# Writing out the engine loops of a binary-weight convolution block, with constant addresses and semaphore values

## The diff under test

The loops of all engines over the images, and the loops of SyncE over loads and stores, become plain Python loops at build time. Each step has its own instructions, with constant addresses and constant semaphore values; `wait_apart` then adds no increment. Because every step now has a number, the branches for "inside a loop" are no longer taken.

```diff
         def image(i):
-            return xs[:, bass.ds(i, 1), :].rearrange("p o n -> p (o n)")
+            return xs[:, i, :]
...
-        def seq(lo, hi, step, loop_lo, loop_hi, eng):
-
-            for t in range(lo, loop_lo):
-                step(t, t % BATCH, t)
-            with eng.Fori(loop_lo // BATCH, loop_hi // BATCH) as b:
-                for j in range(BATCH):
-                    step(b * BATCH + j, j, None)
-            for t in range(loop_hi, hi):
+        def seq(lo, hi, step):
+
+            for t in range(lo, hi):
                 step(t, t % BATCH, t)
...
-        LOOP = (2 * BATCH, B - 2 * BATCH)
         END = B + 4
...
-            with sp.Fori(1, NB) as b:
-                for j in range(BATCH):
-                    sp.wait_ge(x_loaded[j], 16 * b)
-                    sp.dma_start(image(b * BATCH + j), x_dram[bass.ds(b * BATCH + j, 1)].rearrange("o p n -> p (o n)")).then_inc(x_loaded[j], 16)
-            with sp.Fori(0, B - TAIL) as i:
+            for i in range(BATCH, B):
+                sp.wait_ge(x_loaded[i % BATCH], 16 * (i // BATCH))
+                sp.dma_start(xs[:, i, :], x_dram[i]).then_inc(x_loaded[i % BATCH], 16)
+            for i in range(B - TAIL):
                 sp.wait_ge(out_ready, added(i))
-                sp.dma_start(out_dram[bass.ds(i, 1)].rearrange("o p n -> p (o n)"), image(i)).then_inc(stored, 16)
+                sp.dma_start(out_dram[i], xs[:, i, :]).then_inc(stored, 16)
...
-                cols = bass.ds(i, BATCH)
-                late = bass.ds(i + c0, BATCH - c0)
+                cols = slice(i, i + BATCH)
+                late = slice(i + c0, i + BATCH)
...
-                if j == 3 and (tt is None or t + 1 < B):
+                if j == 3 and t + 1 < B:
...
-            seq(0, END, step, *LOOP, pe)
+            seq(0, END, step)
```

More of the change, by code:

```diff
@@ L294, in sign @@
                 nc.scalar.activation(even_odd(planes[0][:, j]), by_parity(image(i)), ACT.Sign,
-                                     bias=neg_mean[:, bass.ds(i, 1)]).then_inc(planes_ready[0], 1)
+                                     bias=neg_mean[:, i:i + 1]).then_inc(planes_ready[0], 1)
             def threshold(i, j, t):
@@ L336, in relu @@
                 act.wait_ge(u_ready, i + 1)
-                nc.scalar.activation(u[:, j, :], u[:, j, :], ACT.Relu, bias=z_bias[:, bass.ds(i, 1)],
-                                     scale=rstd[:, bass.ds(i, 1)]).then_inc(v_ready, 1)
+                nc.scalar.activation(u[:, j, :], u[:, j, :], ACT.Relu, bias=z_bias[:, i:i + 1],
+                                     scale=rstd[:, i:i + 1]).then_inc(v_ready, 1)
             def step(*now):
@@ L347, in step @@
                 relu(*at(-4, *now))
-            seq(-1, END, step, *LOOP, act)
+            seq(-1, END, step)
         @block.vector
@@ L442, in residual @@
                         out=by_parity(u[:, j, :])[:, e], in0=sums[:, e, :].rearrange("p (r c) -> p r c", c=W),
-                        scalar=y_scale[:, bass.ds(i, 1)], in1=by_parity(image(i))[:, e], op0=ALU.mult, op1=ALU.add)
+                        scalar=y_scale[:, i:i + 1], in1=by_parity(image(i))[:, e], op0=ALU.mult, op1=ALU.add)
                 ins.then_inc(u_ready, 1)
@@ L565, in step @@
                     finish(B - 1)
-            seq(0, END, step, *LOOP, dve)
+            seq(0, END, step)
         @block.gpsimd
@@ L654, in bias @@
             def bias(i):
-                nc.gpsimd.tensor_tensor(z_bias[:, bass.ds(i, BATCH)], mean_shift[:], z_shift[:].to_broadcast([P, BATCH]), ALU.add).then_inc(bias_ready, 1)
+                nc.gpsimd.tensor_tensor(z_bias[:, slice(i, i + BATCH)], mean_shift[:], z_shift[:].to_broadcast([P, BATCH]), ALU.add).then_inc(bias_ready, 1)
             def add_input(i, j, t):
@@ L684, in step @@
                     add_input(*at(-5, *now))
-            seq(0, END + 1, step, *LOOP, pool)
+            seq(0, END + 1, step)
         @block.tensor
```

## The computation

```python
def bsign(x): return jnp.sign(x)
def _pad(x):  return jnp.pad(x, ((0, 0), (0, 0), (0, 1), (1, 1)))

def block(x, w1, bn1, w2, bn2):               # x: (32, 128, 32, 32) f32, w: (128, 128, 2, 3)
    out = conv(bsign(_pad(x)), bsign(w1))
    out = relu(batch_norm(out, *bn1))
    out = conv(bsign(_pad(out)), bsign(w2))
    return relu(batch_norm(out, *bn2) + x)

# group norm: 32 groups of 4 channels, per image
result = x + block(group_norm(x), w1, bn1, w2, bn2)
```

## Where the time went without the edit

| | before |
|---|---|
| time, median of 3 runs | 171.04 us (170.65 to 172.0) |
| span of the profiled execution | 168.6 us |
| TensorE (PE) busy | 143.5 us (85%) |
| VectorE (DVE) busy | 149.7 us (89%) |
| ScalarE (ACT) busy | 133.2 us (79%) |
| GpSimd (POOL) busy | 135.4 us (80%) |
| chain that ended last, by engine | POOL 42%, DMA 17%, issue 12%, PE 9%, DVE 8%, ACT 6% |
| granted TensorE clock, mean | 0.976 |

### Its profile

One profiled execution on the slowest core, in us unless ns is written; L12 is line 12 of the kernel. 1 busy time (PEld: TensorE's weight loads), 2 busy tenths in 40 slices (PEclk: granted clock), 3 DMA queues, 4 the chain that ended last, 5 costly groups with the idle time before them and its releaser, 6 DMA issues.

```text
span 168.6 us, 3049 instructions
## 1 busy us (share of the span) xinstructions
PE 143.5 (85%) x625; PEld 59.6 (35%) x625; DVE 149.7 (89%) x288; ACT 133.2 (79%) x150; POOL 135.4 (80%) x232
## 2 busy tenths in 40 slices
PE   7876999899999889994999969994999969999500
PEld 2233444333444334431444334431444324444100
DVE  3599899999999999999699979999699949986891
ACT  3447757997999699983999599993999599969640
POOL 1754525872999969997799969997799989999990
PEclk9999999999999999999999999999999999999955
DMA  5999999999997330345023330335023330344387
GB/s 163 356 402 399 396 409 380 357 322 400 401 388 301 130 124 0 124 162 211 0 107 142 124 124 0 124 155 218 0 108 141 124 126 0 128 171 202 135 310 302
DMA packets 10520, 34.44 MB, mean 204 GB/s; under 512 B 1296, under 2 KB 1296, under 8 KB 10512
## 3 DMA queue, kind: packets, MB, share of 16 engines
q1 hardware_dynamic: 10368, 34.35, 52.7%
q10 hardware_dynamic: 144, 0.00, 0.0%
HBM read 17.57 MB, written 16.78 MB: 204 GB/s over the span
## 4 chain that ended last, share of the span: by engine, by line
POOL 42%; DMA 17%; issue 12%; PE 9%; DVE 8%; ACT 6%; POOLq 2%; SPq 1%; DVEq 1%; ACTq 1%
POOL xs L666 35%; DMA xs<-x 17%; PE acc L753 5%; ACT u L337 3%; DVE u L441 3%; POOL rstd L649 2%; PE acc L735 2%; PE acc L713 2%; DVE diffs L415 1%; ACT planes L294 1%; DVE xs L464 1%; DVE bn L369 1%; ACT planes L309 1%; DVE u L433 1%; POOL neg_mean L644 1%
## 5 line engine op out<-in xcount | busy, mean ns | idle before, releaser
L666 POOL TENSOR_TENSOR xs<-xs,u 128x256 f32 (+1 forms) x116 | 99.9, 898 | 0.6 <-ACT u L337 0.5
L753 PE MATMUL acc<-diffs,w_sign 128*128 128x512 bf16 x324 | 80.0, 383 | 0.8 <-DVE diffs L415 0.7
L415 DVE TENSOR_TENSOR diffs<-planes 128x1088 bf16<-128x1088 bf16 x54 | 46.2, 855 | 7.4 <-ACT planes L309 6.6
L294 ACT ACTIVATE planes<-xs,neg_mean 128x1024 bf16<-128x1024 f32 (+1 forms) x32 | 36.8, 1150 | 16.4 <-POOL neg_mean L644 14.0
L735 PE MATMUL acc<-planes,w_sum 128*128 128x512 bf16 x162 | 44.5, 383 | 2.7 <-ACT planes L294 1.9
L753 PEld LDWEIGHTS acc<-diffs,w_sign 128*128 128x128 bf16 x324 | 30.7, 97 | 42.8 <-DVE diffs L415 4.2
L369 DVE BATCH_NORM_STATS2 bn<-xs 128x6 f32<-128x512 f32 (+1 forms) x64 | 41.7, 674 | 3.2 <-DMA xs<-x 3.2
L441 DVE SCALAR_TENSOR_TENSOR u<-acc,y_scale,xs 128x512 f32<-128x512 f32 x62 | 43.4, 740 | 1.3 <-POOL xs L666 0.7
L337 ACT ACTIVATE u<-u,z_bias,rstd 128x1024 f32<-128x1024 f32 x31 | 38.4, 1238 | 1.7 <-DVE u L441 1.7
L713 PE MATMUL acc<-planes,w_sign 128*128 128x512 bf16 x120 | 29.1, 383 | 10.0 <-ACT planes L294 9.9
L309 ACT ACTIVATE planes<-acc,th_bias 128x1024 bf16<-128x1024 f32 x32 | 35.5, 1109 | 2.2 <-PE acc L713 1.5
(11 more groups left out here) (59 smaller groups left out, 44.5 us busy)
## 6 DMA issues: line engine op xcount, KB each, us to landing
xs<-x SPq DMA_DIRECT2D x31, 512.0 KB, 5.5
out<-xs SPq DMA_DIRECT2D x27, 512.0 KB, 2.6
out<-xs SPq DMA_DIRECT2D x10, 256.0 KB, 2.4
w_raw<-w SPq DMA_DIRECT2D x2, 384.0 KB, 6.5
xs<-x SPq DMA_DIRECT2D x2, 256.0 KB, 2.9
prm_sb<-prm ACTq DMA_DIRECT2D x1, 4.0 KB, 2.9
```

The lines of the kernel that those rows point to most:

```text
L294: nc.scalar.activation(even_odd(planes[0][:, j]), by_parity(image(i)), ACT.Sign, bias=neg_mean[:, bass.ds(i, 1)]).then_inc(planes_ready[0], 1)
L415: nc.vector.tensor_tensor(diffs[l][:, q].rearrange("p e r c -> p e (r c)"), even, odd, ALU.subtract).then_inc(diffs_ready[l], 1)
L666: nc.gpsimd.tensor_tensor(xi, xi, u[:, j, half(h, ADDS)], ALU.add).then_inc(out_ready, 1)
L753: ins = nc.tensor.matmul(sums[:, e, :], w_sign[:, l, e * KW + k, :], diffs[l][:, q, e, :, k:k + W], start=False, stop=(k == KW - 1), skip_ ...
```

## Forecast, written ahead of the run

GpSimd's adds and chain bound the kernel between about 64 and 121 us. Three passes give 1.7 us, the first 0.3, other engines 0.2: 171.0 - 2.2 = 168.8 us, 166.9 to 170.8 in 8 of 10 cases.

## Timing with the edit

Run time went down by 2.7%.

The kernel after takes 166.62 us (median of four runs, 166.19 to 166.84) against 171.12 us (170.65 to 172.0): 4.5 us less, ratio 0.9732, 95% interval 0.9697 to 0.9766. The profiled span fell from 168.6 to 164.6 us.

The account below looks back on a forecast made before the run.

Parts of the forecast that it names:

- what a pass loses: Passes between about 64 and 121 us: each loses about 0.56 us through GpSimd's shorter chain, 1.7 us for three.
- the first pass: Pass from 46 to 64 us: at most 0.4 us of VectorE's idle time can go; 0.3 us taken.
- The forecast's floor: VectorE, busy 18.03 of 19.10 us, is the next limit: no pass much under 18 us while its operations last as long.
- 0.2 us from the other engines: Engines other than GpSimd: shorter issue of their instructions saves some 0.2 us.
- The rival of a longer program: Engines wait for instructions, say 0.7 us on GpSimd in each of four passes: 171.6 us; no separate chance given.

## Afterwards

### Why the prediction had the direction right and the size too small

**The main cause.** The forecast was 168.8 us, 2.2 us less than before; the kernel took 166.62 us, 4.5 us less. GpSimd runs sixteen adds and then a chain of ten dependent small operations in every pass of four images, one after the other, and nothing else fills the gaps of the chain. In the loop an increment of a semaphore stood between each wait and the operation behind it, which made a gap 0.18 us or more instead of 0.07 to 0.08 us. With GpSimd alone written out the kernel took 166.55 us, as with all engines written out (166.62 us); with GpSimd alone looped it took 171.41 us (before: 171.08 us, measured beside it). Put back alone, behind the waits, the increments cost 3.0 us of the 4.5 us (169.66 us); put ahead of the waits, they cost nothing (166.26 us). The rest, 1.5 to 1.75 us, is known by difference: it goes with what else GpSimd's loop has, computed addresses and wait values among it, and was not taken apart.

**Right: what bounds the kernel and what the change removes.** The forecast put the limit on GpSimd between 64 and 121 us and named its chain, the computed addresses and values, and the extra increments as what goes. It did not weigh them against each other.

**Wrong: what a pass loses, 0.56 us forecast and 0.94 to 1.11 us measured.** The forecast took the chain's written-out length, 4.56 us, from one pass of the kernel before that was written out already (121.08 to 139.57 us). That pass was not a clean sample: two of its ten operations were held up by VectorE. These are lines of the timeline of the kernel before in that pass, and behind them the same two operations of GpSimd in a pass of the kernel after:

```profile
136.43 0.72 DVE L415 TENSOR_TENSOR diffs<-planes 128x1088 bf16<-128x1088 bf16 x1 [0.72 <-ACT planes L294]
...
136.46 1.58 POOL L649 TENSOR_TENSOR rstd<-gtmp,neg_half 128x4 f32<-128x4 f32 x1
...
138.56 0.72 DVE L415 TENSOR_TENSOR diffs<-planes 128x1088 bf16<-128x1088 bf16 x1 [1.41 <-ACT planes L309]
...
138.67 0.68 POOL L652 TENSOR_TENSOR mean_shift<-neg_mean,rstd 128x4 f32<-128x4 f32 x1
```

```profile
96.51 1.02 POOL L642 TENSOR_TENSOR rstd<-gtmp,neg_half 128x4 f32<-128x4 f32 x1
...
98.17 0.20 POOL L645 TENSOR_TENSOR mean_shift<-neg_mean,rstd 128x4 f32<-128x4 f32 x1
```

The second takes 0.68 us instead of 0.20 us, and it ends at 139.35 us, 0.07 us after VectorE's `diffs`; the first takes 1.58 us instead of 1.02 us. Together that is 1.04 us. In the four passes that the change wrote out only one operation of the chain is held up so, by 0.46 us, and the chain is 4.0 us. The adds are 13.94 to 13.95 us there, as the forecast had them from its sample (13.93 us to the start of the chain). So the pass became 17.94 us where the forecast had 18.49 us. The trace of the kernel before held a cleaner sample: the chain ahead of its loops, written out too, ran from 40.62 to 44.66 us, 4.04 us.

**Wrong: the first pass, 0.3 us forecast and 1.6 us measured.** The forecast read GpSimd's 2 us without work in the window from 46 to 64 us as slack and took VectorE's 0.4 us of idle time as all that could go. The timeline of GpSimd before has there, behind the start of that cleaner chain:

```profile
40.62 0.20 POOL L644 TENSOR_TENSOR neg_mean<-gstat,neg_share 128x4 f32<-128x4 f32 x1 [3.51 <-DVE gstat L398]
...
44.66 13.98 POOL L666 TENSOR_TENSOR xs<-xs,u 128x256 f32<-128x256 f32 x16
58.60 0.20 POOL L644 TENSOR_TENSOR neg_mean<-gstat,neg_share 128x4 f32 x1
...
64.20 13.48 POOL L666 TENSOR_TENSOR xs<-xs,u 128x256 f32 x16
```

The adds ran without a pause from 44.66 to 58.60 us, and the chain then took 5.6 us to 64.20 us: the unbusy time was the gaps, the very cost in question. That VectorE was busy almost all the time did not protect the pass. These are the windows of the full first pass, before and after (VectorE's is the third pair of figures, busy us and operations):

```profile
44.66:64.20 19.54, 18.40 (x83) 7.65 (x82) 19.13 (x37) 17.89 (x21) 17.57 (x27) 1.00 0.60 238
```

```profile
44.78:62.72 17.94, 16.98 (x76) 7.06 (x75) 17.87 (x34) 16.39 (x20) 17.21 (x27) 1.00 0.62 251
```

In the longer pass VectorE ran 37 operations, in the shorter one 34: before, it used the time to work ahead, so its busy time was no measure of what the pass needed. The first pass also lost more than the others because its adds did not become slower: they took 13.94 us before and after, while those of the three later passes went from about 13.45 to 13.95 us.

**The forecast's floor, no pass much under 18 us: the number held, the reason did not.** The passes became 17.94 us, but that is GpSimd's own sum, 13.95 us of adds and 3.99 us of chain; that it lies so near VectorE's 18 us was luck. With 128 of the 1024 pixels of an image left out of GpSimd's adds the passes fell to 17.27 us, and VectorE's busy time in a pass fell with them from 17.86 to 17.20 us. The forecast had tied its floor to VectorE's operations lasting as long; they did not, `diffs` taking 0.85 instead of 0.90 us on average.

**Wrong, small: 0.2 us from the other engines.** With their loops kept and only GpSimd written out, the time was the same. And the end did not only move earlier: the pass behind the four, written out in both kernels, took 19.00 instead of 18.49 us and gave 0.51 us back. Its adds took 14.48 instead of 13.97 us, since seven of the sixteen instead of six started during a `diffs` of VectorE and took over 1.2 us instead of 0.72 us.

**The rival of a longer program did not show.** GpSimd's written-out gaps are 0.07 to 0.08 us, and in the whole trace the two DMA queues listed as instruction queues moved 12 packets instead of 8.

### What to carry to other kernels

On an engine that is the limit, read the gaps between dependent small operations in the chain of waits, and look what stands between a wait and the operation that it guards: an increment there cost 0.10 us each time, and the same increment ahead of the wait cost nothing. Write out (or clean up) the loop of the limiting engine alone; the loops of four others were free here. And before one pass is taken as the sample of a cheaper form, compare each of its operations with the same operation elsewhere in the trace, since a neighbour's collisions can hide half of the gain, as they did here.

### What the runs showed of the hardware

On GpSimd, an increment of a semaphore behind a wait made the gap to the next operation 0.18 us, and ahead of the wait 0.08 us, though its own record is 0.02 us in both. The Trainium skill, page Advanced Engine Details and Errata, section Sequencer Loop, says that a sequencer puts engine instructions into a queue, where they wait for their semaphores, and that control instructions are run by the sequencer itself. The traces are in line with it: with nothing between its wait and itself, a small operation starts 0.07 to 0.08 us after its predecessor ends. That the operation behind the increment is put into the queue only when the wait has ended is argued from the 0.14 us that follow the increment's record, not measured by itself.

A GpSimd operation of 0.2 us that starts during VectorE's `diffs` ends when that is over. In the third of the four passes that the change wrote out:

```profile
95.38 0.67 DVE L408 TENSOR_TENSOR diffs<-planes 128x1088 bf16<-128x1088 bf16 x1
...
95.44 0.66 POOL L640 TENSOR_TENSOR gtmp<-gtmp 128x4 f32<-128x4 f32 x1
```

`diffs` ends at 96.05 us and the 0.20 us operation at 96.10 us, after 0.66 us. The Trainium skill, page SBUF — State Buffer, section Who interferes with whom, says that a VectorE instruction with two inputs in SBUF contends with a GpSimd instruction that reads SBUF, that the ports they share are locked exclusively, and that the order of issue decides which of the two blocks. The trace agrees, with 0.46 us lost by the later one here. GpSimd's adds show the same: one that starts during a `diffs` takes 1.20 to 1.28 us instead of 0.72 us. Of the sixteen adds of a pass five did so in the last three looped passes of the kernel before (13.49 us in all), six in each of the four passes after (13.98 us), and seven in the pass behind them (14.48 us). Where such collisions fall shifts with every change of timing: that is how half a microsecond went back in each of three passes, and again in the one behind them.
